# Re-placing the stages of a latent-attention kernel in each engine's step order, with all copies of the turned k on ScalarE

### Which function is being tuned?

```python
x = x + xattn(layernorm(x), ctx, W_out, b_out, heads=16)     # ctx: 64 x 257 x 512
#   sim = q @ k.T * d**-0.5 ; attn = softmax(sim) ; out = (attn @ v) @ W_out.T + b_out
x = x + attn(layernorm(x), ...)                               # low-rank q, k, v; rope; softmax over 32
#   query = heads(ct_q @ Wu_q + b) + heads(rope(ct_q @ Wq_r + b)), key likewise, value = heads(ct_kv @ Wu_v + b)
x = x + ffn(layernorm(x), ...)                                # 8 experts, top 1: gelu(x @ W1[e] + b1[e]) @ W2[e] + b2[e]
```

### What does the change do?

Every stage gets new offsets, and a stage that ran at one offset on several engines now has one per engine (`ROOT1` and `ROOT3` for GpSimd's share of X1 and X2, `NORM_HI` and `NORM_LO` for the cutting of the turned norm, `SELF_HI` and `SELF_LO`, `Q_MOVE`, `K_PLACE`, `X3_MOVE`, `RANKED`). XOUT, OUT, the moves of qkv and SOFT_PLACE get a list with a step for every part. The four copies of the turned k onto the diagonal of `k_block` (32 x 512 each) are all ScalarE's; before, VectorE made two (L1114) and ScalarE two (L850), both at TURN_K + 1. The work itself is the same.

```diff
-(INVERT, SPREAD_INV, SPREAD_LAST, WEIGH_LAST, X_BIAS, ATT, ATT_INV, ATT_HI, ATT_LO, XOUT, X1, SCALE1, TURN1, QKV, OUT_BIAS, TURN_Q, TURN_K,
- SELF, SOFT, SOFT_EXP, SOFT_SUM, SOFT_SCALE, SOFT_TURN, SOFT_PLACE, AV, OUT, X2, SCALE3, TURN3, GATE, CHOOSE, RANK,
- QUERIES) = (
-    -5, -3, 0, 1, -6, 2, 3, 4, 4, 8, 17, 19, 21, 24, 26, 41, 41, 45, 46, 46, 50, 48, 56, 55, 63, 83, 89, 86, 95, 105, 105, 118, -54)
-
-MEASURE_X, SCALE_X = 2 * STEPS + 4, 2 * STEPS + 5
-LATER = {"OUT": (6, 0), "X2": (12, 0), "SCALE3": (25, 8), "TURN3": (36, 0), "GATE": (28, 0), "CHOOSE": (29, 0), "RANK": (17, 0)}
+INVERT, SPREAD_INV, SPREAD_LAST, WEIGH_LAST = -5, -4, 1, -3
+ATT, ATT_INV, ATT_HI, ATT_LO = 5, 6, 4, 12
+X_BIAS, XOUT, X1, ROOT1, SCALE1 = -28, (8, 9, 11, 13), 16, 20, 18
+TURN1, NORM_HI, NORM_LO = 21, 19, 19
+QKV = tuple(range(24, 40))
+QKV_MOVE, ROTATE, OUT_BIAS = (28, 31, 36, 40), 30, 21
+TURN_Q, Q_MOVE, TURN_K, K_PLACE, K_PLACE_DVE = 44, 44, 41, 41, 45
+SELF, SOFT, SOFT_EXP, SOFT_SUM, SOFT_SCALE, SOFT_TURN, SOFT_PLACE = 46, 49, 49, 50, 56, 56, (53, 55, 60, 62)
+AV, SELF_HI, SELF_LO, OUT, X2, ROOT3 = 66, 66, 70, (81, 85, 86, 87), 89, 85
+SCALE3, TURN3, X3_MOVE, GATE, CHOOSE, RANK, RANKED = 90, 95, 96, 105, 105, 120, 120
+QUERIES, QUERIES_MOVE = -55, -54
+
+MEASURE_X, ROOT_X, SCALE_X = 25, 26, 30
+LATER = {'OUT': (16, -4), 'X2': (19, 0), 'SCALE3': (26, 12), 'TURN3': (29, 7), 'GATE': (38, 14), 'CHOOSE': (31, 4), 'RANK': (25, 1)}
+
+ACT_K = (0, 1, 2, 3)
+DVE_K = tuple(hl for hl in range(HL) if hl not in ACT_K)
+K_PARTS = (len(ACT_K) > 0) + (len(DVE_K) > 0)
 SCORE_AT = (0, 0)
 MAX_AT = (2, 2)
-KEYS_AT = (5, 7)
-KEYS_LOAD_AT = 6
-TURN_P_AT = (6, 8)
-ATTEND_AT = (10, 12)
-KEEP_AT = (7, 9)
+KEYS_AT = (6, 7)
+KEYS_LOAD_AT = 8
+TURN_P_AT = (7, 8)
+ATTEND_AT = (10, 11)
+KEEP_AT = (7, 8)
 ...
+def part_at(step, offsets, later=(0, 0)):
+
+    for part, offset in enumerate(offsets):
+        t = tile_at(step, offset, later)
 ...
-                until.wait_ge(k_placed, 2 * t + 2)
+                until.wait_ge(k_placed, K_PARTS * (t + 1))
 ...
-            t = tile_at(step, TURN_K + 1)
-            if t >= 0:
+            t = tile_at(step, K_PLACE)
+            if t >= 0 and ACT_K:
                 until.wait_ge(k_turned, t + 1)
                 until.wait_ge(self_scored, t)
                 until.wait_ge(zeroed, 2)
-                for hl in (1, 3):
+                for hl in ACT_K:
                     rows = slice(hl * HD, (hl + 1) * HD)
                     src = banks[bank_of["k"]][rows, :].rearrange("p (g b j) -> p g b j", g=G, b=BT)
                     done = act.activation(k_block[rows, :, :, hl, :], src, ACT.Copy)
```

More of the change, by code:

```diff
@@ L38 @@
 TILE = BT * STEPS
-(INVERT, SPREAD_INV, SPREAD_LAST, WEIGH_LAST, X_BIAS, ATT, ATT_INV, ATT_HI, ATT_LO, XOUT, X1, SCALE1, TURN1, QKV, OUT_BIAS, TURN_Q, TURN_K,
- SELF, SOFT, SOFT_EXP, SOFT_SUM, SOFT_SCALE, SOFT_TURN, SOFT_PLACE, AV, OUT, X2, SCALE3, TURN3, GATE, CHOOSE, RANK,
- QUERIES) = (
-    -5, -3, 0, 1, -6, 2, 3, 4, 4, 8, 17, 19, 21, 24, 26, 41, 41, 45, 46, 46, 50, 48, 56, 55, 63, 83, 89, 86, 95, 105, 105, 118, -54)
-MEASURE_X, SCALE_X = 2 * STEPS + 4, 2 * STEPS + 5
-LAST_STEP = TILE * T + RANK + 2 + 8
-LATER = {"OUT": (6, 0), "X2": (12, 0), "SCALE3": (25, 8), "TURN3": (36, 0), "GATE": (28, 0), "CHOOSE": (29, 0), "RANK": (17, 0)}
+INVERT, SPREAD_INV, SPREAD_LAST, WEIGH_LAST = -5, -4, 1, -3
[10 more added lines that the diff above has]
+MEASURE_X, ROOT_X, SCALE_X = 25, 26, 30
+LAST_STEP = TILE * T + RANKED + 1 + 8
+LATER = {'OUT': (16, -4), 'X2': (19, 0), 'SCALE3': (26, 12), 'TURN3': (29, 7), 'GATE': (38, 14), 'CHOOSE': (31, 4), 'RANK': (25, 1)}
+ACT_K = (0, 1, 2, 3)
+DVE_K = tuple(hl for hl in range(HL) if hl not in ACT_K)
+K_PARTS = (len(ACT_K) > 0) + (len(DVE_K) > 0)
 SCORE_AT = (0, 0)
 MAX_AT = (2, 2)
-KEYS_AT = (5, 7)
-KEYS_LOAD_AT = 6
-TURN_P_AT = (6, 8)
-ATTEND_AT = (10, 12)
-KEEP_AT = (7, 9)
+KEYS_AT = (6, 7)
[3 more added lines that the diff above has]
+KEEP_AT = (7, 8)
 DVE_PROB = (1,)
@@ L157, in tile_at @@
     return t - 1 if rest == 0 and 1 <= t <= T - 2 else -1
-def part_at(step, offset, parts, later=(0, 0)):
-    for part in range(parts):
-        t = tile_at(step, offset + part, later)
+def part_at(step, offsets, later=(0, 0)):
+    for part, offset in enumerate(offsets):
+        t = tile_at(step, offset, later)
         if t >= 0:
@@ L367, in program @@
     bank_of = {"queries": 0, "xout": 0, "norm": 1, "qkv0": 1, "qkv2": 1, "out": 2, "gate": 0, "av": 0, "qkv1": 2, "q": 1, "k": 0, "norm3": 1, "rank": 0, "qkv3": 0, "self": 1}
-    step_of = {"queries": QUERIES, "xout": XOUT, "norm": TURN1, "qkv0": QKV, "qkv1": QKV + 4, "qkv2": QKV + 8, "qkv3": QKV + 12,
-               "q": TURN_Q, "k": TURN_K, "self": SELF, "av": AV, "out": OUT, "norm3": TURN3, "gate": GATE, "rank": RANK}
+    step_of = {"queries": QUERIES, "xout": XOUT[0], "norm": TURN1, "qkv0": QKV[0], "qkv1": QKV[4], "qkv2": QKV[8], "qkv3": QKV[12],
+               "q": TURN_Q, "k": TURN_K, "self": SELF, "av": AV, "out": OUT[0], "norm3": TURN3, "gate": GATE, "rank": RANK}
     later_of = {"out": LATER["OUT"], "norm3": LATER["TURN3"], "gate": LATER["GATE"], "rank": LATER["RANK"]}
@@ L390, in emptied_stage @@
             return qkv_moved, 4 * t + int(stage[3]) + 1
-        return (k_placed, 2 * t + 2) if stage == "k" else (emptied[stage], t + 1)
+        return (k_placed, K_PARTS * (t + 1)) if stage == "k" else (emptied[stage], t + 1)
     def bank_before(stage, t):
@@ L617, in stages @@
                 turn_queries(t)
-            t, c = part_at(step, XOUT, G)
+            t, c = part_at(step, XOUT)
             if t >= 0:
@@ L633, in stages @@
                 turn(norm_w, bank, norm_turned)
-            t, part = part_at(step, QKV, 4 * G)
+            t, part = part_at(step, QKV)
             if t >= 0:
@@ L696, in stages @@
                 done.then_inc(av_done, 1)
-            t, c = part_at(step, OUT, G, LATER["OUT"])
+            t, c = part_at(step, OUT, LATER["OUT"])
             if t >= 0:
@@ L816, in stages @@
         def stages(step):
-            t = tile_at(step, QUERIES)
+            t = tile_at(step, QUERIES_MOVE)
             if t >= 1:
@@ L831, in stages @@
                 scale(x_tile[t % 4][:, :], norm_w[:, :], "s", normed_s)
-            t = tile_at(step, TURN1)
+            t = tile_at(step, NORM_HI)
             if t >= 0:
@@ L836, in stages @@
                 act.activation(op_hi[OP_NORM][:, :, :], split3(banks[bank_of["norm"]]), ACT.Copy).then_inc(norm_hi, 1)
-            t = tile_at(step, TURN_Q + 1)
+            t = tile_at(step, Q_MOVE)
             if t >= 0:
@@ L855, in stages @@
                 act.activation(soft[:, :], soft[:, :], ACT.Exp).then_inc(soft_exped, 1)
-            t, bl = part_at(step, SOFT_PLACE, BT)
+            t, bl = part_at(step, SOFT_PLACE)
             if 0 <= t < T - 1:
@@ L863, in stages @@
                 act.activation(soft_block[rows, :, bl, :], soft_t[rows, :].rearrange("p (h i) -> p h i", h=H), ACT.Copy).then_inc(soft_placed, 1)
-            t = tile_at(step, AV + 1)
+            t = tile_at(step, SELF_HI)
             if t >= 0:
@@ L876, in stages @@
                 scale(x_tile[t % 4][:, :], norm3[:, :], "r", normed_r)
-            t = tile_at(step, TURN3 + 1, LATER["TURN3"])
+            t = tile_at(step, X3_MOVE, LATER["TURN3"])
             if t >= 0:
@@ L1069, in stages @@
                 measure(x_tile[t % 4][:, :], "s", measured_s)
-            t = tile_at(step, TURN1 + 1)
+            t = tile_at(step, NORM_LO)
             if t >= 0:
@@ L1073, in stages @@
                 cut_low(OP_NORM, split3(banks[bank_of["norm"]]), norm_hi, t + 1, norm_lo)
-            t = tile_at(step, QKV + 4)
+            t = tile_at(step, QKV_MOVE[0])
             if t >= 0:
@@ L1082, in stages @@
                 dve.tensor_tensor(qk[:, 0, 0:QW], banks[bank_of["qkv0"]][:, 0:QW], bias_qk[:, 0, 0:QW], ALU.add).then_inc(qkv_moved, 1)
-            t = tile_at(step, QKV + 8)
+            t = tile_at(step, QKV_MOVE[1])
             if t >= 0:
@@ L1092, in stages @@
                 dve.tensor_tensor(qk[:, 1, 0:n], bank[:, K_AT - QW:QW], bias_qk[:, 1, 0:n], ALU.add).then_inc(qkv_moved, 1)
-            t = tile_at(step, QKV + 12)
+            t = tile_at(step, QKV_MOVE[2])
             if t >= 0:
@@ L1100, in stages @@
                 dve.tensor_tensor(v_w[t % 2][:, 0:QW - m], bank[:, m:QW], bias_v[:, 0:QW - m], ALU.add).then_inc(qkv_moved, 1)
-            t = tile_at(step, QKV + 16)
+            t = tile_at(step, QKV_MOVE[3])
             if t >= 0:
@@ L1105, in stages @@
                 dve.tensor_tensor(v_w[t % 2][:, n:D], banks[bank_of["qkv3"]][:, 0:QW], bias_v[:, n:D], ALU.add).then_inc(qkv_moved, 1)
-            t = tile_at(step, TURN_K + 1)
-            if t >= 0:
+            t = tile_at(step, K_PLACE_DVE)
+            if t >= 0 and DVE_K:
                 until.wait_ge(k_turned, t + 1)
@@ L1110, in stages @@
                 until.wait_ge(zeroed, 2)
-                for hl in (0, 2):
```

(13 more changed lines are left out.)

### What did one profiled run look like?

The page is one execution under the profiler, slowest core; times in us unless marked ns, Lnnn a source line. Parts: engine busy times, 40 slices in busy tenths (PEclk is TensorE's granted clock), DMA queues, the critical chain, the costliest instruction groups (busy, mean ns, idle before and its releaser), DMA issues.

```text
span 900.0 us, 26139 instructions
## 1 busy us (share of the span) xinstructions
PE 773.6 (86%) x10442; PEld 573.5 (64%) x10442; DVE 604.1 (67%) x1195; ACT 422.1 (47%) x1063; POOL 319.6 (36%) x638
## 2 busy tenths in 40 slices
PE   4896988979788897978889797888979888999998
PEld 3543756758566675757667585766767665566664
DVE  3476766767776676677676677767654645678883
ACT  2353454544644455454645455454541344555552
POOL 2013333223333323233332223333230234776652
PEclk9998898989898898989889898988989889999999
DMA  9955455546646463554645465374250199654430
GB/s 265 314 133 101 135 120 119 146 98 135 151 107 145 118 154 105 121 130 96 173 114 136 98 154 130 97 176 110 35 193 32 52 355 393 210 170 141 149 120 4
DMA packets 113848, 129.05 MB, mean 143 GB/s; under 512 B 13950, under 2 KB 80766, under 8 KB 113728
## 3 DMA queue, kind: packets, MB, share of 16 engines
q1 hardware_dynamic: 105984, 109.26, 46.6%
q0 software_dynamic: 5520, 16.26, 5.3%
q10 hardware_dynamic: 2224, 1.86, 0.8%
HBM read 114.76 MB, written 14.42 MB: 144 GB/s over the span
## 4 chain that ended last, share of the span: by engine, by line
PE 55%; DVE 14%; issue 10%; POOL 8%; ACT 7%; SPq 3%; DMA 2%; ACTq 0%; POOLq 0%; DVEq 0%
PE bank L497 11%; PE bank L498 8%; PE bank L499 8%; PE bank L1551 7%; PE scores L548 3%; PE scores L538 3%; PE bank L562 3%; PE bank L491 3%; ACT prob L813 2%; POOL operand_lo L1283 2%; DVE k_block L1114 2%; PE scores L1529 2%; PE scores L1531 2%; PE scores L1530 2%; PE bank L602 2%
## 5 line engine op out<-in xcount | busy, mean ns | idle before, releaser
L813 ACT ACTIVATE prob<-scores,negmax 128x257 f32<-128x257 f32 x256 | 118.0, 476 | 85.0 <-DVE negmax L1021 84.7
L548 PE MATMUL scores<-consts,prob 128*128 128x128 f32 x512 | 89.5, 303 | 60.7 <-ACT prob L813 60.7
L1021 DVE TENSOR_REDUCE negmax<-scores 128x2 f32<-128x514 f32 x128 | 82.0, 682 | 67.4 <-PE scores L538 67.4
L548 PEld LDWEIGHTS scores<-consts,prob 128*128 128x128 f32 x512 | 67.5, 156 | 73.4 <-ACT prob L813 68.1
L497 PE MATMUL bank<-qkv_hi,operand_hi 128*128 128x396 f32 x256 | 100.1, 391 | 3.9 <-DVE operand_lo L1025 3.8
L1011 DVE STREAM_TRANSPOSE k_t<-keys 128x512 f32<-128x512 f32 x128 | 88.1, 690 | 3.1 <-DMA keys<-in_ctx 3.0
L498 PE MATMUL bank<-qkv_lo,operand_hi 128*128 128x396 f32 x256 | 89.0, 348 | 0.1
L499 PE MATMUL bank<-qkv_hi,operand_lo 128*128 128x396 f32 x256 | 88.7, 347 | 0.0
L1551 PE MATMUL bank<-w_all,hidden 128*128 x184 | 82.8, 592 | 0.6 <-ACT hidden L1604 0.6
L562 PEld LDWEIGHTS bank<-prob_t,context 128*32 128x32 f32 x4096 | 48.7, 115 | 45.5 <-issue 45.2
L1647 DVE TENSOR_TENSOR w_lo<-w_all,w_hi 128x512 fp32r<-128x512 f32 x89 | 69.5, 839 | 0.1
(11 more groups left out here) (245 smaller groups left out, 1743.2 us busy)
## 6 DMA issues: line engine op xcount, KB each, us to landing
keys<-in_ctx SPq DMA_DIRECT2D x256, 128.0 KB, 4.6
context<-in_ctx SPq DMA_DIRECT2D x64, 512.0 KB, 4.7
w_all<-in_L_ffn_W SPq DMA_DIRECT2D x16, 1024.0 KB, 10.2
b<-in_L_ffn_b SPq DMA_DIRECT2D x23, 256.0 KB
norm_scratch<-norm SPq DMA_DIRECT2D x16, 256.0 KB, 2.0
x_tile<-in_x SPq DMA_DIRECT2D x8, 256.0 KB, 4.8
x_pair<-in_x SPq DMA_DIRECT2D x8, 256.0 KB, 4.8
x_scratch<-x_tile SPq DMA_DIRECT2D x8, 256.0 KB, 2.6
```

The costliest lines, as they stand in the source:

```text
L548: done = pe.transpose(scores[:, 2 * pair, at:at + P], prob[pair][:, gg, c * P:(c + 1) * P], ident)
L813: act.activation(prob[pair][:, gg, :], scores[:, g, 0:J], ACT.Exp, bias=negmax[b % 2][:, g:g + 1], accum_out=sums[t % 2][:, g, bl:bl + 1]) ...
L1021: dve.tensor_reduce(negmax[b % 2][:, 2 * pair:2 * pair + 2], scores[:, 2 * pair:2 * pair + 2, 0:J], AX.X, ALU.max, negate=True).then_inc(m ...
```

### How long did it take before?

| what | value |
|---|---|
| median of 3 runs (lowest, highest) | 898.3 us (891.43, 898.49) |
| the profiled execution, its own time and span | 901.93 us, 900.0 us |
| TensorE matmul busy | 773.6 us, 86% |
| VectorE, ScalarE, GpSimd busy | 604.1, 422.1, 319.6 us (67%, 47%, 36%) |
| chain that ended last | PE 55%, DVE 14%, issue 10%, POOL 8%, ACT 7% |
| granted TensorE clock, mean | 0.926 of full speed |

### What happened to the run time?

The kernel now needs 5.0% less time.

| | before | after |
|---|---|---|
| median | 896.29 us (4 runs, 891.43 to 898.49) | 850.36 us (4 runs, 849.27 to 852.42) |
| ratio to before, 95% interval | | 0.9497 [0.945, 0.9545] |
| span of the profiled execution | 900.0 us | 848.6 us |
| TensorE matmul busy, 10442 instructions in both | 773.6 us | 745.6 us |
| span less matmul busy | 126.4 us | 103.0 us |

The kernel is 46 us faster. Between the two profiled executions the span is 51.4 us shorter, as the one before, at 901.93 us, lies above its median: 23.4 us are less idle time of TensorE, and 28.0 us are matmuls that took less time for the same instructions.

A forecast was written before the change was run, and what follows sets the result against it. TensorE was taken to bound the tiles, except for waits at each tile's start. From 898.3 us, 30 us for an earlier XOUT and 12 us for the clock were subtracted, giving 856 us, range 822 to 882.

The forecast's parts named there:

- The exps behind the third norm's scaling: ScalarE at each tile's start: exps wait behind the third norm's scaling; putting that scaling behind them gives back 1.6 us.
- The copies taken off VectorE: VectorE at each tile's start: without its two k copies, 1.34 us, the first maximum comes up to 1.3 us earlier.
- 2.0 us a tile at XOUT: Start of XOUT: of 2.9 us gained at the first exp, 2.0 us a tile remain; 15 tiles, 30 us.
- The clock: TensorE after both waits at tile start: shorter idle pieces may keep full clock; up to 52 us, likeliest net 12.
- The way to slower: Four copies before q's move delay SELF by 1.3 us a tile, no exp gain: 918 us; slower by over 1%, 0.08.

### Why the prediction held, and where one of its terms was mis-sized

**Main cause.** At the start of every tile TensorE could not turn the first probabilities for 3.6 us, waited 1.45 us more ahead of XOUT (the product of the attention with W_out), and ran at half clock for about 7 us. The change brings the first exps forward in two ways. TensorE's idle time falls from 5.9 to 3.9 us a tile (420 - 356.84 us over 10.75 periods, 420 - 374.06 us over 11.88). What is left, from 180 to 600 us, comes in pieces of at most about 1 us, and over the whole span the time at half clock falls from 133 to 51 us. With the two ways alone put into the old order the kernel took 862.45 us against 896.4, 34 of the 46 us; with TensorE's clock kept up there as well it took 854.7 us, where the whole change took 850.4.

**The exps behind the third norm's scaling.** The prediction read that ScalarE stood idle for 4.10 us at SCALE3 and started the exps 1.6 us after the first maximum. It held: in the kernel after, the first exp starts at 429.45, right behind the first maximum. With only this reordered in the old kernel the time was 878.3 us, 18 us less. The Trainium skill, "PSUM — Partial Sum Buffer", section "Engine vs sequencer instructions", calls ScalarE's queue a strict FIFO; the trace agrees, as ScalarE sat idle for 4.10 us ahead of the scaling while exps whose maximum was ready stood behind it.

**The copies taken off VectorE.** Predicted was a maximum up to 1.3 us earlier, and with the above 2.9 us at the first exp. With only the copies moved in the old kernel the time was 875.1 us, 21 us less, and the maximum came 1.1 us earlier. In the new order it came only 0.7 us earlier: it starts 1.66 us after the scores and not 2.35, as VectorE now waits 1.81 us for OUT's last product ahead of X2 (the sum that OUT feeds), which stands before the maximum. The first exp starts 2.35 us after the scores and not 4.64, so 2.3 us of the 2.9 arrived. Nor did the copies have to leave in the new order: with two of them back on VectorE, in that wait of 1.81 us, the kernel took 852.65 us, as fast as without. In the old order no other place on VectorE was tried. The two parts together give 34 us and not 18 + 21 = 39; the difference is no larger than the intervals of these runs allow, and no cause for it was looked for.

**2.0 us a tile at XOUT.** This was the prediction's first term, 30 us. From the tile's first scores to XOUT's first product it was 431.43 - 422.42 = 9.01 us before and 434.10 - 427.10 = 7.00 us after: 2.0 us. The mean idle time fell by 2.0 us a tile too. The size is right, and the way to it only in part: the prediction took 2.9 us at the first exp and 0.9 us lost again at the third norm, and in the kernel after it was 2.3 us and 0.3. With the two parts alone in the old order it was 2.7 us and 0.7, near to the prediction's way, and 2.0 us at XOUT as well.

**The clock.** This step was mis-sized. The prediction put the fall of the clock behind both waits; the windows have it at about 429.3 us, after the first and before the second. It took 12 us of up to 52 as the likeliest net, a share that it read from no row. The matmul busy time fell by 28.0 us for the same 10442 instructions, at a mean clock of 0.970 instead of 0.926. With the clock kept up by added products and no wait of another engine shortened, the old kernel took 877.24 us, 20 us less. So the clock, measured by itself in the old order, is worth about 20 us and not 12. In the change, the gain of 46 us less the 30 of the first term leaves 16 us for the clock and all else, with 3.9 us given back at the tail. The forecast of 856 us came within 6 us of the time; 2 us of that are its starting value of 898.3 us, where four runs had 896.3, and that the clock's term was not further off was luck. With the two parts in the old order, keeping the clock up gave 8 of the 12 us by which they fall short of the whole change. The new order reaches this with less idle time and fewer falls, but short waits alone do not keep the clock up: it fell again at about 406 us, where the waits of the 5 us before were 0.78, 0.25 and 0.44 us. Which of the other offsets spares the clock was not tried.

**The way to slower.** Four copies ahead of q's move were to hold up SELF (the product of q and k) by 1.3 us a tile, for 918 us. They did not: in the kernel after, ScalarE was idle for 1.98 us between the copies and q's move, as it waits there for TensorE's turn of q. The wait of 0.69 us before SELF is for q's move, and with two copies back on VectorE it was 0.69 us as well.

**What was not foreseen.** The wait before the turn of the third norm ends by VectorE's softmax shift (1.01 us, `soft` L1134), which frees the bank, and not by the scaling that the prediction named; the two end within 0.05 us of each other. And 3.9 us are given back behind the last tile, where the offsets of the last two tiles differ; this wasn't tried.

### What carries over to other kernels?

An instruction that waits in an in-order queue makes all behind it wait: look for the engine that idles in front of work whose own inputs are there, and put the late-fed instruction behind it. When a stall of the main engine is longer than its others, count the slow clock after it as part of its price, and measure that part by filling the wait with products that nobody reads, sized from a measured duration, and look in the trace whether another wait of the stage, as for its bank, still stands ahead of them. A copy needs no other engine if its engine has a wait to put it in.

### What did the runs show of the hardware?

- A wait of 3.6 us with nothing on TensorE was followed by about 7 us at 1.2 GHz (mean granted clock 0.52 from 429 to 436 us), which began some 1.2 us after the work did. A tile start with waits of 0.69, 1.01 and 0.81 us and work between them stayed at 2.4 GHz, but about 406 us the clock fell for 3.4 us with no wait over 0.78 us in the 5 us before. The kernel after still has 51 us at half clock.
- Half clock costs less than half of its time: in the old order the added products took some 84 us of it away (122 to 38 us, by the median mean clocks of 0.932 and 0.979 of those runs) and gave 20 us. Part of those microseconds were waits anyway; TensorE was busy in 5.55 of the 7 us above.
- Products of 128 x 512 in the split fp32r form followed each other at 0.43 us at half clock and 0.23 us at full clock. The Trainium skill, "TensorE: Matmul & The Clock Gate", section "Wait — 56ns, not 53.3ns?", has 426.7 and 215.7 ns from start to start for 512 columns. The half-clock figure agrees; at full clock the trace is 0.01 us longer.
- One plain f32 product of 128 x 256 is two instructions in the trace and takes 0.45 us in all (24 in 5.45 us). Count instructions and products apart before sizing anything by them.
